# Squares by halves in the projections of the first block, and the identity and the mask cast on GpSimd

## The chip, the cores and the metric

The kernel runs on 8 cores of one Trainium2 chip. Every core runs the same program on its own stretch of the sequence, and no core waits for another. The metric is the device time of one execution, in microseconds (us), of the slowest core.

## The reference

x has 2,048 tokens of 128 channels. Three blocks follow one another, each behind a layer norm and each added to x: a local-attention transformer of two layers (window 64, 8 heads of 64) weighted 0.5, a causal attention of 16 heads of 8, and the local transformer again. The change lies in the first of the three. One of its layers begins so:

```
qkv = h @ wqkv                       # 128 -> 3 * 512
q, k, v = jnp.split(qkv, 3, axis=-1) # then 8 heads of 64 each
q = l2norm(q) * qs                   # t / clip(norm(t), 1e-12), per head
k = l2norm(k) * ksc
q, k = rotary_xpos(q, k)
sim = jnp.einsum('bhwid,bhwjd->bhwij', bq, bk)   # window and the one before
sim = jnp.where(mask, -jnp.finfo(sim.dtype).max, sim)
```

## The kernel before

The program is written with a block of instructions for each engine, in a fixed order, and semaphores between them. `ffn_block(which)` is the local transformer: `which == 0` is the first block, with all N = 16 tiles of 128 tokens on each core, and `which == 1` the last, with only the core's own 3 tiles. Between them stands `causal_block`. `which == 0` runs two layers, L = 0 and 1. A layer has a projection phase, an attention phase (16 steps, one a tile) and an MLP phase (4 groups of 4 tiles).

In the projection phase of the first block each tile i goes through this loop:

- TensorE, `project(i)` (L1028): two products of 512 columns, q and k, into two neighbouring PSUM banks, `qk_bank(i)` and the next. There are three such pairs, so project(i) first waits for the semaphore `unit` of tile i - 3. Each fp32 product is two passes in the trace, so q and k are four. Then `project_v(i)` (L1034), two more passes. In both layers TensorE turns the next group of the input between tiles (`turn`, L1016), and in the last two tiles it turns k and q of tile 0 (`turn_qk`, L1057).
- ScalarE, `square(i)` (L855): one instruction squares both banks, 1,024 columns, into `sq[i % 2]` (the rooms of `pt` and `oT`). It waits for `qkv`, which the k product sends. Then `root_norms(i - 1)` (L830, L833), `out_v(i)` (L840, v out of PSUM) and, in the tiles in which TensorE turned a group, two copies `out_y` (L821, L822).
- VectorE, `sum_squares(i)` (L557), one sum over the 1,024 squares; `invert_norms(i - 1)` (L566) and `take(i - 1)` (L593), which multiplies q and k by the inverse norm, out of PSUM into `qk`, and sends `unit`.
- GpSimd rotates the first four tiles by itself (`cosine` L481, `sine` L348, sum L492) and later the cosine part of every tile; VectorE does the rest during attention (L348, L549).

Attention needs two constants in bf16: the identity (`K.identb`, 128 x 128) and the mask (`mask`, 128 x 2,048), both cast from fp32. The fp32 mask arrives in the room of `ta`, which is GpSimd's place for the cosine part, so GpSimd waits for both casts (`const_b`) before its first `cosine`. Before the change ScalarE makes the casts in tile 4 of layer 0, behind `out_v` and `out_y` (L889, L890).

GpSimd in layer 0 normalizes 8 tiles of x (`ln_apply`, L107), clears part of `kt` (L442), waits for the rotation tables (`rope_in`) and multiplies them by q_scale and k_scale (`scale_tables`, L438), and then waits for `const_b`.

Of the kernel before, what the change touches and what calls it, by code (L numbers as in the profile page):

```python
# [19 lines left out]
ACT = mybir.ActivationFunctionType  # L20
# [16 lines left out]
INNER = HEADS * DH  # L37
# [24 lines left out]
def past(eng, sem, value):  # L62

    if isinstance(value, int) and value <= 0:
        return
    eng.wait_ge(sem, value)
# [36 lines left out]
def ln_apply(eng, engine, K, S, n, tiles=None, done="ln_y"):  # L103

    eng.wait_ge(S["ln_rstd"], n + 1)
    for i in tiles or LN_TILES[n]:
        engine.tensor_scalar(K.y[:, i, :], K.x[:, i, :], K.mv[:, i, 0:1], K.rstd_at(i),  # L107
                             ALU.subtract, ALU.mult).then_inc(S[done], 1)


def ln_scalar(act, nc, K, S, n):

    tiles = LN_TILES[n]
    cut = slice(min(tiles), max(tiles) + 1)
    act.wait_ge(S["ln_var"], n + 1)
    nc.scalar.activation(K.sd[:, cut], K.vare[:, cut], ACT.Sqrt).then_inc(S["ln_sd"], 1)
# [32 lines left out]
TILE_BASE = [sum(TILES[:L]) for L in range(2 * DEPTH + 1)]  # L149
# [83 lines left out]
def ffn_block(nc, K, S, dram, which, given=None):  # L233
# [7 lines left out]
    NGR = N // G  # L241
# [8 lines left out]
    with ExitStack() as stack:  # L250
        def sb(name, shape, dt=F32):
            return stack.enter_context(nc.sbuf_tensor(f"{name}_{which}", shape, dt))
# [4 lines left out]
        mask = sb("mask", [P, N, P], BF16)  # L257
# [23 lines left out]
        rc, rs, maskf, shifts = given.rc, given.rs, given.maskf, given.shifts  # L281
# [7 lines left out]
        pt = sb("pt", [P, HEADS, P])  # L289
# [6 lines left out]
        ps = stack.enter_context(nc.psum_tensor(f"ps_{which}", [P, 8, 512], F32))  # L296
# [3 lines left out]
        sq = (pt[:, :, :].rearrange("p h t -> p (h t)"), oT_room[:, :])  # L300
        qt = qkt[:, 0:2 * INNER].rearrange("p (s b t) -> p s b t", s=2, b=INNER // P)

        kt = qkt[:, 2 * INNER:].rearrange("p (b s t) -> p b s t", s=2, b=INNER // P)
# [26 lines left out]
        def qk_bank(i):  # L330
            return 2 * (i % 3)
# [84 lines left out]
        def _(pool):  # L416
# [8 lines left out]
            nc.gpsimd.memset(zrow[:, :], 0.0).then_inc(S["z_set"], 1)  # L425
            if which == 0:
                ln_apply(pool, nc.gpsimd, K, S, 1, LN_POOL, "ln_y_pool")
            for l in range(DEPTH):
                L = DEPTH * which + l

# [89 lines left out]
        def _(dve):  # L520
# [13 lines left out]
            for l in range(DEPTH):  # L534
                L = DEPTH * which + l
# [14 lines left out]

                def sum_squares(i, p):
                    if which == 0:
                        dve.wait_ge(S["squares"], TILE_BASE[L] + i + 1)
                    else:
                        dve.wait_ge(S["square"][0], N * l + i + 1)
                        dve.wait_ge(S["square"][1], N * l + i + 1)
                    nc.vector.tensor_reduce(ss[:, i], sq[p].rearrange("p (h d) -> p h d", d=DH),  # L557
                                            AX_X, ALU.add).then_inc(S["sumsq"], 1)
# [253 lines left out]
        def _(act):  # L812
            ln_scalar(act, nc, K, S, 3 * which)
            for l in range(DEPTH):
                L = DEPTH * which + l
# [8 lines left out]
                def root_norms(g):  # L824
                    act.wait_ge(S["sumsq"], TILE_BASE[L] + g + 1)
                    act.wait_ge(S["floor_set"], which + 2)
                    past(act, S["inv_norm"], TILE_BASE[L] + g - 1)
                    if which == 0:

                        nc.scalar.activation(nrm[:, g % 2, :, 1], ss[:, g], ACT.Relu, bias=floor[:, 0:1]  # L830
                                             ).then_inc(S["above"], 1)
                        act.wait_ge(S["above"], TILE_BASE[L] + g + 1)
                        nc.scalar.activation(nrm[:, g % 2, :, 0], nrm[:, g % 2, :, 1], ACT.Sqrt, bias=floor[:, 1:2]  # L833
                                             ).then_inc(S["norms"], 1)
                        return
                    nc.scalar.activation(nrm[:, g % 2, :, 0], ss[:, g], ACT.Sqrt).then_inc(S["norms"], 1)

                def out_v(i):
                    act.wait_ge(S["v_mm"], TILE_BASE[L] + i + 1)
                    nc.scalar.copy(v[:, i + 1],  # L840
                                   ps[:, v_bank(i)].rearrange("p (h d) -> p h d", d=DH)).then_inc(S["v_out"], 1)
# [8 lines left out]
                                         ACT.Square).then_inc(S["square"][z], 1)  # L850

                def square(i):
                    act.wait_ge(S["qkv"], TILE_BASE[L] + i + 1)
                    past(act, S["sumsq"], TILE_BASE[L] + i - 1)
                    nc.scalar.activation(sq[i % 2], ps[:, qk_bank(i):qk_bank(i) + 2].rearrange("p b n -> p (b n)"),  # L855
                                         ACT.Square).then_inc(S["squares"], 1)

                def out_turned(i, p, z):


                    if not 0 <= i < N:
                        return
                    act.wait_ge(S["tq" if z == 0 else "tk"], TILE_BASE[L] + i + 1)
                    past(act, S["scores"], 2 * (TILE_BASE[L] + i - (z == 0)))
                    nc.scalar.copy(kt[:, :, p, :] if z else qt[:, p], ps[:, kq_bank(i, z)].rearrange("p (c t) -> p c t", t=P)  # L865
                                   ).then_inc(S["qt" if z == 0 else "kt"], 1)
# [7 lines left out]
                for i in range(N):  # L874
                    if which == 0:
                        if i == 0 and l == 0:
                            ln_scalar(act, nc, K, S, 1)
                        square(i)
                        if i > 0:
                            root_norms(i - 1)  # L880
                        if i >= N - 2:
                            out_turned(0, 0, N - 1 - i)
                        out_v(i)
                        if l + 2 <= i < NGR + 1:
                            out_y(i - 1)
                        if l == 0 and i == NGR:
                            act.wait_ge(S["ident_in"], 16)
                            act.wait_ge(S["consts"], 48)
                            nc.scalar.copy(K.identb[:, :], K.ident[:, :]).then_inc(S["const_b"], 1)  # L889
                            nc.scalar.copy(mask[:, :, :], maskf[:, :, :]).then_inc(S["const_b"], 1)  # L890
                    else:
                        if i == 0:
                            square_half(0, 0)
                        square_half(i, 1)
                        if i + 1 < N:
                            square_half(i + 1, 0)
                        if i < N - 1:
                            root_norms(i)
                        if i == 1:
                            out_v(0)  # L900
                            out_v(1)
# [95 lines left out]
        def _(pe):  # L997
            pe.wait_ge(S["ident_in"], 16)
            for l in range(DEPTH):
                L = DEPTH * which + l  # L1000
# [18 lines left out]
                def project(i):  # L1019
                    p = i % 2  # L1020
                    pe.wait_ge(S["ht"], 2 * (GROUP_BASE[L] + i // G + 1))

                    if which == 0:
                        past(pe, S["unit"], TILE_BASE[L] + i - 2)
                        if i == 2 and l > 0:
                            pe.wait_ge(S["y_mlp"], TILE_BASE[L])
                    for z in range(2):
                        mm = nc.tensor.matmul(ps[:, qk_bank(i) + z, :], yT[:, P * i:P * (i + 1)],  # L1028
                                              wqkv[:, INNER * z:INNER * (z + 1)], start=True, stop=True)
                    mm.then_inc(S["qkv"], 1)  # L1030

                def project_v(i):
# [170 lines left out]
                for i in range(N):  # L1203
                    project(i)
                    if which == 0 and i >= N - 2:
                        turn_qk(0, N - 1 - i)
                    if which == 0:
                        project_v(i)
                    if which == 0 and l + 2 <= i < NGR + 1:
                        turn(L, i - 1)  # L1210
# [62 lines left out]
                for g in range(NGR):  # L1273
                    pe.wait_ge(S["hT"], 2 * (GROUP_BASE[L] + g + 1))
                    pe.wait_ge(S["hT_first"], L + 1)
                    for c, (h0, hc) in enumerate(CH):
                        u = NC_ * g + c
                        past(pe, S["gate"], NC_ * GROUP_BASE[L] + u - 1)
                        for half in range(2):
                            mm = nc.tensor.matmul(ps[0:hc, 2 * (u % 2) + half, 0:W],  # L1280
                                                  w1[:, half * HID + h0:half * HID + h0 + hc],
                                                  hT[:, W * g:W * (g + 1)], start=True, stop=True)
# [577 lines left out]
SEMS = """first_zero consts rope_in const_b  # L1860
w_qkv scaled kt_zero w_o w_mlp exchanged v_zero z_set st_in
tp ht qkv v_mm squares v_out sumsq qk_out norms norm_max floor_set inv_norm raw_rot
unit above cos_part sin_part o_norm to rot tq tk qt kt scores neg_max exps ptr pt pv row_sum ot wo_mm y_attn
hid_ones h_first h_first_tp hT_first h_stat h_aggr h_var h_sd h_rstd h_norm h_tp hT w1_mm gelu gate w2_mm y_mlp
x_first x_in ident_in x_attn x_ffn stored ln_stat ln_aggr ln_var ln_sd ln_rstd ln_y ln_y_pool
c_w c_in c_batt c_zero c_ones c_bias c_tp c_turned c_qkv c_biased c_cos c_sin c_rot c_hi c_qs c_ks c_lo c_v
# [82 lines left out]
```

## Time and profile before

| | |
|---|---|
| time of 2 runs, us | median 759.13 (757.13 to 761.12) |
| the profiled execution, us | 756.18, with a span of 754.4 from first to last instruction on its slowest core, core 6 |
| spans of cores 0 to 7, us | 744.0, 748.8, 752.7, 752.9, 753.3, 752.7, 754.4, 745.7 |
| mean granted TensorE clock of cores 0 to 7 | 0.974, 0.970, 0.949, 0.949, 0.946, 0.947, 0.963, 0.972 |
| busy share of core 6's span | TensorE 88%, VectorE 66%, ScalarE 63%, GpSimd 26% |

The trace is of one execution. In it the projection phase of layer 0 stretches from 13.75 to about 71 us, and that of layer 1 from 215.4 to about 264 us. The busy share over the whole span says little here, since the phases have different limits; the prediction reads the two projection phases and what stands right behind them.

### The profile page before, as it was taken

How to read it: one execution, taken by the hardware profiler on the slowest of the kernel's cores; microseconds unless marked ns; L12 is line 12 of the kernel's file. 1: busy time of each engine (PE TensorE's matmuls, PEld its weight loads, DVE VectorE, ACT ScalarE, POOL GpSimd, SP SyncE). 2: the span in 40 equal slices, each digit the busy share in tenths (PEclk: the TensorE clock that was granted, in tenths of full speed). 3: DMA queues.
4: the chain of work that ended last, by engine and by line, in shares of the span. 5: the costliest groups of instructions: out<-in, count | busy, mean ns of one | idle time of the engine just before them, and what ended most of it. 6: DMA issues, size and time to landing. Idle time of an engine off the chain costs nothing. (4 is left out here: it accounts for less than half of the span.)

```text
span 754.4 us, 15490 instructions; the slowest of 8 cores (744.0 to 754.4 us)
## 1 busy us (share of the span) xinstructions
PE 666.8 (88%) x5699; PEld 442.7 (59%) x5699; DVE 497.0 (66%) x1112; ACT 477.8 (63%) x1253; POOL 195.3 (26%) x142
## 2 busy tenths in 40 slices
PE   3998899998989979999897777799999998888886
PEld 1334688885643368888555655445555545566465
DVE  2788888656458888874657898587877601633733
ACT  1868698984357779998533354556565686383573
POOL 0597645100419534320000330000000000540510
PEclk9999999999999999999899878799999999899999
DMA  3701233333010033333000500000000000040120
GB/s 105 220 1 56 59 87 103 95 103 126 1 29 0 0 98 84 101 87 86 2 0 1 162 4 1 1 0 1 1 1 1 1 1 1 1 131 15 45 69 11
DMA packets 27307, 35.71 MB, mean 47 GB/s; under 512 B 8456, under 2 KB 15840, under 8 KB 26592
## 3 DMA queue, kind: packets, MB, share of 16 engines
q1 hardware_dynamic: 27232, 34.71, 16.0%
q8 instruction: 46, 0.75, 0.4%
q14 instruction: 29, 0.24, 0.1%
HBM read 14.58 MB, written 0.20 MB: 20 GB/s over the span
## 5 line engine op out<-in xcount | busy, mean ns | idle before, releaser
L1552 DVE TENSOR_REDUCE c_mparts<-c_ps 128x1 f32<-128x512 f32 (+2 forms) x192 | 118.8, 654 | 37.2 <-PE c_ps L1739 21.6
L1646 ACT ACTIVATE c_pr<-c_ps 128x768 f32<-128x768 f32 (+2 forms) x128 | 93.4, 771 | 56.0 <-PE c_ps L1754 47.9
L927 ACT ACTIVATE sS<-ps,mx 128x128 f32<-128x128 f32 x304 | 107.0, 378 | 29.1 <-DVE mx L605 29.1
L481 POOL TENSOR_TENSOR ta<-qk,rc 128x1024 f32<-128x1024 f32 x32 | 75.5, 2360 | 100.5 <-DVE tb L348 80.9
L605 DVE TENSOR_REDUCE mx<-ps 128x4 f32<-128x512 f32 x76 | 48.9, 685 | 63.4 <-PE ps L1088 63.4
L1739 PE MATMUL c_ps<-c_kT,c_qmT 128*128 128x512 f32 (+2 forms) x192 | 83.7, 469 | 5.8 <-DVE c_vv L1469 3.8
L1028 PE MATMUL ps<-wqkv,sS 128*128 128x512 f32 x152 | 76.0, 628 | 9.5 <-DMA qks<-in_k_scale 5.8
L1754 PE MATMUL c_ps<-c_qT,c_kT 128*128 128x384 f32 (+2 forms) x256 | 70.4, 361 | 2.6 <-ACT c_qT L1636 1.7
L927 ACT ACTIVATION_READ_ACCUMULATOR sS<-ps,mx 128x1 f32 x304 | 66.0, 217 | 0.0
L1739 PEld LDWEIGHTS c_ps<-c_kT,c_qmT 128*128 128x128 f32 x192 | 39.0, 207 | 44.2 <-DVE c_mparts L1552 36.5
L1106 PE MATMUL ps<-ident,sS 128*128 128x128 f32 x304 | 48.8, 284 | 11.5 <-ACT sS L927 7.6
L1754 PEld LDWEIGHTS c_ps<-c_qT,c_kT 128*128 128x128 f32 x256 | 46.8, 195 | 18.6 <-ACT c_pr L1646 11.9
L1028 PEld LDWEIGHTS ps<-wqkv,sS 128*128 128x128 f32 x152 | 27.6, 197 | 49.8 <-issue 41.6
L1772 PE MATMUL c_ps<-c_pr,c_vv 128*32 128x384 f32 (+2 forms) x512 | 52.2, 480 | 0.0
L419 POOL MEMSET v<- 128x512 f32 x2 | 1.2, 598 | 189.0 <-DVE y_tok L107 188.7
L909 ACT COPY pt<-ps 128x512 f32<-128x512 f32 x76 | 49.4, 659 | 1.1 <-PE ps L1106 1.1
L1280 PE MATMUL ps<-qk,w 128*128 128x512 f32 (+1 forms) x96 | 48.0, 634 | 1.0 <-DVE qk L802 0.7
L1084 PEld LDWEIGHTS ps<-qkt 64*64 64x64 f32 x608 | 34.9, 137 | 19.3 <-issue 18.2
L1147 PE MATMUL ps<-wo,oT 128*128 128x128 f32 x304 | 41.5, 279 | 4.5 <-ACT oT L917 2.4
L1057 PE MATMUL ps<-ident,qk 128*128 128x128 f32 x304 | 42.2, 280 | 3.5 <-POOL qk L509 3.5
L1123 PE MATMUL ps<-ve,pt 128*64 128x64 f32 x608 | 43.5, 225 | 1.5 <-ACT oT L917 1.5
L1084 PE MATMUL ps<-qkt 64*64 64x128 f32 x608 | 43.3, 281 | 1.6 <-ACT qkt L865 1.6
(193 smaller groups left out, 1443.4 us busy)
## 6 DMA issues: line engine op xcount, KB each, us to landing
vs<-v SPq DMA_DIRECT2D x38, 256.0 KB, 2.3
ve<-v SPq DMA_DIRECT2D x76, 128.0 KB, 2.4
wqkv<-in_wqkv SPq DMA_DIRECT2D x4, 768.0 KB, 4.9
rc<-in_rope_cc SPq DMA_DIRECT2D x2, 1024.0 KB, 9.8
rs<-in_rope_s SPq DMA_DIRECT2D x2, 1024.0 KB, 12.6
w<-in_w SPq DMA_DIRECT2D x4, 341.0 KB
x_tok<-in_x SPq DMA_DIRECT2D x4, 256.0 KB, 11.4
ta<-in_local_mask SPq DMA_DIRECT2D x1, 1024.0 KB, 6.8
```

The costliest lines, as they stand in the source:

```text
L481: nc.gpsimd.tensor_tensor(by_head(ta[:, i % 2]), by_head(qk[:, i]), rc[:, i].rearrange("p z a d -> p z (a d)").rearrange("p z (o d) -> p z ...
L605: nc.vector.tensor_reduce(mx[:, p, 4 * z:4 * z + 4], ps[:, 2 + z].rearrange("p (j k) -> p j k", k=P), AX_X, ALU.max, negate=True).then_inc ...
L909: nc.scalar.copy(pt[:, 4 * z:4 * z + 4, :], ps[:, 4 + z].rearrange("p (h t) -> p h t", t=P)).then_inc(S["pt"], 1)
L927: nc.scalar.activation(prob[:, p, s, :], ps[:, 2 + z, j * P:(j + 1) * P], ACT.Exp, bias=mx[:, p, s:s + 1], accum_out=rsum[:, p, s:s + 1]). ...
L1028: mm = nc.tensor.matmul(ps[:, qk_bank(i) + z, :], yT[:, P * i:P * (i + 1)], wqkv[:, INNER * z:INNER * (z + 1)], start=True, stop=True)
L1084: nc.tensor.matmul(out[0:64, :].rearrange("p (w t) -> p w t", w=2), qt[r:r + DH, p, b, 0:64], windows[:, 1:3] if p else windows[:, 0:4:3], ...
L1106: mm = nc.tensor.transpose(ps[:, 4 + z, j * P:(j + 1) * P], prob[:, i % 2, 4 * z + j, :], K.ident[:, :])
L1552: nc.vector.tensor_reduce(mparts[:, n % 2, HG * j + h, part:part + 1], ps[:, max_bank(unit), 0:width], AX_X, ALU.max).then_inc(S["c_max"], 1)
L1646: nc.scalar.activation(pr[:, step % 2, 2 * pair:2 * pair + 2, off:], ps[:, 2 * (unit % 2):2 * (unit % 2) + 2, off:QW], ACT.Exp, scale=floa ...
L1739: mm = nc.tensor.matmul(out[:, 0:width], qmT[:, n, h, P * j:P * (j + 1)], kT[:, n, 512 * part:512 * part + width], start=True, stop=not la ...
L1754: mm = nc.tensor.matmul(out[:, off:QW], kT[:, n, P * kt:P * (kt + 1)], qT[:, n % 2, 2 * pair + a, off:], start=True, stop=True, skip_group ...
L1772: mm = nc.tensor.matmul(ps[SLOT * h:SLOT * (h + 1), ACC, off:QW], vv[:, kt, HG * g + h, :], pr[:, step % 2, h, off:], start=(kt == 0), sto ...
```

## The change

There are two parts.

1. `square(i)` of the first block becomes two instructions of 512 columns, one for q and one for k. The first waits for a new semaphore `q_mm`, which the q product of `project(i)` sends, and the second for `qkv` as before. Both send `squares`, and VectorE waits for twice the count. This holds for both layers. The last block (`square_half`) is not touched.
2. The two casts leave ScalarE and stand on GpSimd, ahead of the loop over the layers: behind its eight tiles of layer norm and ahead of clearing `kt` and scaling the tables.

```diff
--- before.py
+++ after.py
@@ -425,6 +425,10 @@
             nc.gpsimd.memset(zrow[:, :], 0.0).then_inc(S["z_set"], 1)
             if which == 0:
                 ln_apply(pool, nc.gpsimd, K, S, 1, LN_POOL, "ln_y_pool")
+                pool.wait_ge(S["ident_in"], 16)
+                pool.wait_ge(S["consts"], 48)
+                nc.gpsimd.tensor_copy(K.identb[:, :], K.ident[:, :]).then_inc(S["const_b"], 1)
+                nc.gpsimd.tensor_copy(mask[:, :, :], maskf[:, :, :]).then_inc(S["const_b"], 1)
             for l in range(DEPTH):
                 L = DEPTH * which + l
 
@@ -550,7 +554,7 @@
 
                 def sum_squares(i, p):
                     if which == 0:
-                        dve.wait_ge(S["squares"], TILE_BASE[L] + i + 1)
+                        dve.wait_ge(S["squares"], 2 * (TILE_BASE[L] + i + 1))
                     else:
                         dve.wait_ge(S["square"][0], N * l + i + 1)
                         dve.wait_ge(S["square"][1], N * l + i + 1)
@@ -850,10 +854,11 @@
                                          ACT.Square).then_inc(S["square"][z], 1)
 
                 def square(i):
-                    act.wait_ge(S["qkv"], TILE_BASE[L] + i + 1)
                     past(act, S["sumsq"], TILE_BASE[L] + i - 1)
-                    nc.scalar.activation(sq[i % 2], ps[:, qk_bank(i):qk_bank(i) + 2].rearrange("p b n -> p (b n)"),
-                                         ACT.Square).then_inc(S["squares"], 1)
+                    for z in range(2):
+                        act.wait_ge(S["qkv" if z else "q_mm"], TILE_BASE[L] + i + 1)
+                        nc.scalar.activation(sq[i % 2][:, z * INNER:(z + 1) * INNER], ps[:, qk_bank(i) + z],
+                                             ACT.Square).then_inc(S["squares"], 1)
 
                 def out_turned(i, p, z):
 
@@ -883,11 +888,6 @@
                         out_v(i)
                         if l + 2 <= i < NGR + 1:
                             out_y(i - 1)
-                        if l == 0 and i == NGR:
-                            act.wait_ge(S["ident_in"], 16)
-                            act.wait_ge(S["consts"], 48)
-                            nc.scalar.copy(K.identb[:, :], K.ident[:, :]).then_inc(S["const_b"], 1)
-                            nc.scalar.copy(mask[:, :, :], maskf[:, :, :]).then_inc(S["const_b"], 1)
                     else:
                         if i == 0:
                             square_half(0, 0)
@@ -1027,6 +1027,8 @@
                     for z in range(2):
                         mm = nc.tensor.matmul(ps[:, qk_bank(i) + z, :], yT[:, P * i:P * (i + 1)],
                                               wqkv[:, INNER * z:INNER * (z + 1)], start=True, stop=True)
+                        if which == 0 and z == 0:
+                            mm.then_inc(S["q_mm"], 1)
                     mm.then_inc(S["qkv"], 1)
 
                 def project_v(i):
@@ -1860,7 +1862,7 @@
 SEMS = """first_zero consts rope_in const_b
 w_qkv scaled kt_zero w_o w_mlp exchanged v_zero z_set st_in
 tp ht qkv v_mm squares v_out sumsq qk_out norms norm_max floor_set inv_norm raw_rot
-unit above cos_part sin_part o_norm to rot tq tk qt kt scores neg_max exps ptr pt pv row_sum ot wo_mm y_attn
+unit above q_mm cos_part sin_part o_norm to rot tq tk qt kt scores neg_max exps ptr pt pv row_sum ot wo_mm y_attn
 hid_ones h_first h_first_tp hT_first h_stat h_aggr h_var h_sd h_rstd h_norm h_tp hT w1_mm gelu gate w2_mm y_mlp
 x_first x_in ident_in x_attn x_ffn stored ln_stat ln_aggr ln_var ln_sd ln_rstd ln_y ln_y_pool
 c_w c_in c_batt c_zero c_ones c_bias c_tp c_turned c_qkv c_biased c_cos c_sin c_rot c_hi c_qs c_ks c_lo c_v
```

On ScalarE, around tile 4 of layer 0, each row is an instruction with the semaphores that it waits for. Before, `pt` and `oT` take the squares, `nrm` the norms, `v` the values and `sS` the turned input:

```order
27 L840 COPY v<-ps 128x512 [waits v_mm]
28 L821 COPY sS<-ps 64x512 [waits tp]
29 L822 COPY sS<-ps 64x511
30 L889 CAST identb<-ident 128x128 [waits consts,ident_in]
31 L890 CAST mask<-ta 128x2048
32 L855 ACTIVATE oT<-ps 128x1024 [waits sumsq,qkv]
33 L830 ACTIVATE nrm<-ss,floor 128x16 [waits inv_norm,floor_set,sumsq]
```

The same place after:

```order
32 L844 COPY v<-ps 128x512 [waits v_mm]
33 L825 COPY sS<-ps 64x512 [waits tp]
34 L826 COPY sS<-ps 64x511
35 L860 ACTIVATE oT<-ps 128x512 [waits q_mm,sumsq]
36 L860 ACTIVATE oT<-ps 128x512 [waits qkv]
37 L834 ACTIVATE nrm<-ss,floor 128x16 [waits inv_norm,floor_set,sumsq]
```

The casts are gone from between tiles 4 and 5, and the square of tile 5 is two instructions, the first of which waits for the q product alone.

On GpSimd, from the last tiles of the layer norm to the first rotation (`qkt` holds `kt`, `ta` the fp32 mask first and the cosine part later), before:

```order
12 L107 TENSOR_SCALAR y_tok<-x_tok,mv,rstd 128x128 x7
13 L442 MEMSET qkt 128x4x128
14 L438 TENSOR_TENSOR rc<-rc,qks 128x512 [waits w_qkv,rope_in]
15 L438 TENSOR_TENSOR rs<-rs,qks 128x512
16 L481 TENSOR_TENSOR ta<-qk,rc 128x1024 [waits scaled,unit,const_b,rope_in]
```

and after:

```order
12 L107 TENSOR_SCALAR y_tok<-x_tok,mv,rstd 128x128 x7
13 L430 CAST identb<-ident 128x128 [waits consts,ident_in]
14 L431 CAST mask<-ta 128x2048
15 L446 MEMSET qkt 128x4x128
16 L442 TENSOR_TENSOR rc<-rc,qks 128x512 [waits w_qkv,rope_in]
17 L442 TENSOR_TENSOR rs<-rs,qks 128x512
18 L485 TENSOR_TENSOR ta<-qk,rc 128x1024 [waits scaled,unit,const_b,rope_in]
```

The casts stand between the layer norm and the clearing of `kt`, so everything behind them on GpSimd comes after them.

## Rows read from the trace of the kernel before

**Rows 1.** Busy time by engine, granted clock and DMA share of stretches; core 6, then core 3.

```profile
core 6: us, PE busy (x) PEld busy (x) DVE busy (x) ACT busy (x) POOL busy (x), PEclk, DMA share, GB/s
...
34.50:45.90 11.40, 9.13 (x16) 3.57 (x17) 6.67 (x9) 7.39 (x13) 9.64 (x6) 0.85 0.00 1
...
232.80:262.00 29.20, 27.76 (x67) 10.96 (x66) 26.08 (x31) 20.55 (x42) 22.71 (x13) 1.00 0.00 0
...
core 3: us, PE busy (x) PEld busy (x) DVE busy (x) ACT busy (x) POOL busy (x), PEclk, DMA share, GB/s
34.50:45.90 11.40, 8.77 (x20) 3.31 (x19) 9.54 (x12) 7.92 (x16) 11.13 (x7) 1.00 0.00 1
```

**Rows 2.** Timeline of core 6: start us, length us, engine, line, operation; steady projection tiles.

```profile
49.96 1.95 PE L1028 MATMUL ps<-wqkv,sS 128*128 128x512 f32 x4
...
51.75 1.02 PE L1034 MATMUL ps<-wqkv,sS 128*128 128x512 f32 x2
...
51.95 1.02 ACT L855 ACTIVATE pt<-ps 128x1024 f32<-128x1024 f32 x1 [0.83 <-PE ps L1028]
...
53.01 1.22 DVE L557 TENSOR_REDUCE ss<-pt 128x16 f32<-128x1024 f32 x1 [0.23 <-ACT pt L855]
...
54.42 1.22 DVE L593 TENSOR_TENSOR qk<-ps,ss 128x1024 f32<-128x1024 f32 x1
...
55.79 1.96 PE L1028 MATMUL ps<-wqkv,sS 128*128 128x512 f32 x4
```

**Rows 3.** Timeline of core 6: the tiles around the two casts, first layer.

```profile
30.75 1.03 ACT L855 ACTIVATE pt<-ps 128x1024 f32<-128x1024 f32 x1
...
33.89 0.30 ACT L889 CAST identb<-ident 128x128 bf16<-128x128 f32 x1
34.09 1.89 ACT L890 CAST mask<-ta 128x2048 bf16<-128x2048 f32 x1
...
36.01 1.02 ACT L855 ACTIVATE oT<-ps 128x1024 f32<-128x1024 f32 x1
...
39.85 3.36 PE L1028 MATMUL ps<-wqkv,sS 128*128 128x512 f32 x4 [0.63 <-DVE qk L593]
...
43.25 1.02 ACT L855 ACTIVATE oT<-ps 128x1024 f32<-128x1024 f32 x1 [3.27 <-PE ps L1028]
```

**Rows 4.** Core 6, second layer: two squares in the timeline, then the group of v copies.

```profile
238.61 1.03 ACT L855 ACTIVATE oT<-ps 128x1024 f32<-128x1024 f32 x1 [1.10 <-PE ps L1028]
...
261.95 1.02 ACT L855 ACTIVATE oT<-ps 128x1024 f32<-128x1024 f32 x1 [0.62 <-PE ps L1028]
...
L840 ACT COPY v<-ps 128x512 f32<-128x512 f32 x10 | 5.7, 569 | 0.0
```

**Rows 5.** Timeline of core 6, GpSimd only: first layer.

```profile
20.37 6.35 POOL L107 TENSOR_SCALAR y_tok<-x_tok,mv,rstd 128x128 f32<-128x128 f32 x8 [18.90 <-DVE rstd L100]
26.67 0.53 POOL L442 MEMSET qkt<- 128x512 f32 x1
30.68 1.28 POOL L438 TENSOR_TENSOR rc<-rc,qks 128x512 f32<-128x512 f32 x1 [3.49 <-DMA rs<-in_rope_s]
...
36.12 2.35 POOL L481 TENSOR_TENSOR ta<-qk,rc 128x1024 f32<-128x1024 f32 x1 [2.92 <-ACT mask L890]
...
67.78 2.37 POOL L481 TENSOR_TENSOR ta<-qk,rc 128x1024 f32<-128x1024 f32 x1
```

**Rows 6.** Groups of instructions by shape, GpSimd: its one copy.

```profile
L1434 POOL COPY c_ks<-c_kbias 128x256 f32<-128x256 f32 x1 | 0.6, 643 | 0.6 <-DMA c_bproj<-in_b_proj 0.6
```

**Rows 7.** DMA issues: KB each, median us from issue to landing; the mask.

```profile
ta<-in_local_mask SPq DMA_DIRECT2D x1, 1024.0 KB, 6.8
```

**Rows 8.** Timeline of core 6: SyncE issues the constant behind the mask.

```profile
16.96 0.43 SPq L193 DMA_DIRECT2D shifts<-in_shifts  x1
```

**Rows 9.** Timeline of core 6, VectorE only: first steps of attention, first layer.

```profile
77.73 1.29 DVE L605 TENSOR_REDUCE mx<-ps 128x4 f32<-128x512 f32 x2 [2.46 <-PE ps L1088]
...
82.11 2.92 DVE L549 TENSOR_TENSOR qk<-ta,tb 128x1024 f32<-128x1024 f32 x1
```

## The prediction

> **What bounds the kernel now.** I read the two projection phases of the first block, since both parts of the change lie there. The busy times of stretches come first. In the steady part of layer 1's projections, 29.20 us, TensorE is busy for 27.76, VectorE for 26.08 and ScalarE for 20.55 [rows 1]. No engine is idle for long, and ScalarE, which the change loads and unloads, is the least busy of the three. So the limit must be a ring of waits, and the timeline shows it [rows 2]. TensorE starts q and k of a tile at 49.96. ScalarE's square waits for the end of k and starts at 51.95. VectorE's sum waits for the square and starts at 53.01. The inverse norms and `take` of the tile before stand behind it on VectorE, the take from 54.42 to 55.64. It frees the pair of banks for the tile after next, which TensorE starts at 55.79. The ring is 55.79 - 49.96 = 5.83 us for two tiles, 2.915 a tile. Layer 1 agrees: from 238.61 to 261.95 are 8 tiles, 2.918 each [rows 4].
>
> Then the place of the casts [rows 3]. From the square at 30.75 to the identity cast at 33.89 ScalarE has no gap: in the tiles with `out_y` it is itself the bound, at 3.14 us a tile. The casts hold it until 36.01. Behind them q and k of a later tile take 3.36 us in place of 1.96 [rows 2, 3], and the granted clock of that stretch is 0.85, which is a part of it at 1.2 GHz in place of 2.4. On core 3 the same stretch, with the same casts, is granted 1.00 [rows 1].
>
> **The casts leave ScalarE.** They cost it 36.01 - 33.89 = 2.12 us on the ring, on every core, and nothing stands there now. The low clock cost this core more: from the square at 36.01 to that of two tiles later, at 43.25, are 7.24 us [rows 3], and the ring takes 5.83 for two tiles, so 1.41. I take TensorE's idle time behind the casts for what let the clock fall, and count both: 3.5 us. The spans in the table say how much of that the metric sees. Core 3, without the fall, has 752.9 against core 6's 754.4; with 1.4 less to gain it ends level with core 6.
>
> **The casts on GpSimd.** Its layer norm ends at 20.37 + 6.35 = 26.7 us; the mask was issued just before 16.96 and took 6.8 to land, so by 23.8 [rows 5, 7, 8]. The shifts, which the cast also waits for, are smaller and issued right behind. Behind the casts stand the clearing of `kt` (0.53) and the scaling, which now waits for the tables until 30.68 and then takes 2 x 1.28; `cosine(0)` starts at 36.12, held by the mask cast for 2.92 [rows 5]. The trace has no cast on GpSimd. The cheapest near row is the memset, 0.53 for 512 columns, so 2.1 for the mask; the dearest is the layer norm's, 6.35 / 8 = 0.79 for 128, so 12.7. The nearest is its copy, 0.643 for 256 columns [rows 6], so 5.1, and 0.3 for the identity. I take 5.1: the casts end at 32.1, `kt` is cleared at 32.7, the tables are scaled at 35.2, and `cosine(0)` starts 0.9 us earlier than before. Hidden, cost 0. At 2.1 the tables stay the last wait and it is 2.9 earlier, which gains nothing, since TensorE first needs rotated tiles at the end of the phase. At 12.7 it is 6.7 late, which is a rival below.
>
> The Trainium skill (GPSIMD Engine Reference, 4.1 Engine selection) says that work with one input runs on GpSimd at roughly VectorE's line rate. VectorE sums 1,024 columns in 1.22 us [rows 2], so by that rule the mask would take an estimated 2.4 us, the casts would end well before the tables land, and the late rival would have no chance. No run here shows which.
>
> **The squares by halves.** The first half runs beside the k product, and the ring then holds only the second. ScalarE's copy of v, also 128 x 512 out of PSUM, takes 0.57 [rows 4], and I price a half so. Then the ring loses 1.02 - 0.57 = 0.45 and becomes 5.38, or 2.69 a tile. The next limits: TensorE's four passes of q and k take 51.75 - 49.96 = 1.79 to the start of v [rows 2], and six at that rate 2.68; VectorE has 1.41 from sum to take and 1.22 for the take, 2.6. All three meet at 2.7, so 2.69 holds and no more is to be had.
>
> Where it applies: in layer 0 the ten intervals from tile 4 to tile 14, in layer 1 the nine from tile 5 to tile 14. 19 x 0.225 = 4.3 us. The interval to tile 15 gains nothing: TensorE has the four transposes of tile 0 there as well. The last tile's own square ends 0.45 earlier behind its product, 0.9 in both layers. In the three tiles a layer in which ScalarE is the bound (2 to 4), two halves cost 2 x 0.57 - 1.02 = 0.12 more, -0.7 in all. Net 4.5. Bounds: 0 if something else holds 2.9, and 19 x 0.3 = 5.7 if VectorE's 2.6 were reached, and 3 us less than 4.5 if each new wait cost ScalarE another 0.1 on the ring. The increment of `q_mm` rides on a product that is there anyway.
>
> **The added wait.** Behind the first half on ScalarE stands only the second; what stood ahead, `out_v` of the tile before, still does. The first half never waits for more than the whole did.
>
> **Behind the phases.** ScalarE's last square leads through `root_norms`, the load of the table for Exp and the exps into attention; all shift together. GpSimd shifts by 0.9 only, while the others come 2.1 + 1.4 + 2.25 + 0.1 = 5.9 earlier. Its `cosine(4)`, 67.78 to 70.15 [rows 5], becomes 66.9 to 69.2, and VectorE's sines of that tile, which end at 77.73 - 2.46 = 75.27, come to about 68.1 to 69.4. They collide: a VectorE addition that ran beside a `cosine` took 2.92 [rows 9] for what is about 1.2 alone. But VectorE is idle for 2.46 us right behind [rows 9], and that covers it. Cost 0.
>
> The Trainium skill (GPSIMD Engine Reference, 8. Key points) names this contention: GpSimd shares its SBUF interfaces with VectorE instructions that have two SBUF inputs. By it sums and takes are not slowed by the casts, as they read one tensor from SBUF; the trace agrees as far as the sums beside the rotation go, 1.22 us [rows 2].
>
> **The sum.** 2.1 + 1.4 + 4.5 = 8.0 us. Against the profiled execution that is 756.18 - 8.0 = 748.2. The median of the two runs is 759.13, 3.0 above the profiled one, so I expect 759.13 - 8.0 = 751.1 us, 1.1% less.
>
> **The rivals.**
> 1. TensorE holds 2.9. It is busy for 27.76 of 29.20 [rows 1], 2.78 a tile. Against it: its ends are modelled, and starts in a row give 2.68. Then halves give nothing but -0.7 + 0.9, and the gain is 3.7: 755.4.
> 2. GpSimd is late. With a cast of 12.7, tile 3 is rotated about 6.7 later than before, at 71.9 in place of 65.2 (67.78 less the scaling of 2.56 [rows 5]), while VectorE wants to start the sines at 68.1; 3.8 late less 2.46 idle is 1.3, and collisions of about 1.7 in the next steps come on top: a gain of 5.0, 754.1.
> 3. More falls away. The mean granted clock of core 6 is 0.963 over its span, so it falls elsewhere too; if the shift spares it one more such fall in each layer, 1.4 each, and VectorE's 2.6 a tile, 19 x 0.06, give 8.0 + 2.8 + 1.2 = 12.0: 747.1.
> 4. Slower. The mask cast on GpSimd is far dearer than any row. VectorE's stall before the first sines is the cast less 11.4 us (26.7 + 0.3 + cast + 0.53 + 2.56 against 36.12, then 65.2 against 68.1 + 2.46). It eats the gain of 8.0 from 19.4 us on, 9.5 ns a column against 6.2 in the dearest row [rows 5]. At 22 us: 759.13 + 2.6 = 761.7. Only the absence of a row speaks for it.
>
> **How the numbers follow.** Forecast 0.68, TensorE 0.14, late GpSimd 0.06, more 0.08, slower 0.04. The range of 746.0 to 757.0 holds rivals 1 to 3 and the spread of the two runs, 2 us to each side. A change by over 2%, 15.2 us, is about what a measurement of this kernel can tell from none. The forecast and rivals 1, 2 and 4 lie within; only the far ends of 3 and 4 reach out. Faster 0.02, within 0.97, slower 0.01.
>
> **What would show it.** Right: squares of 0.57 in pairs, the first starting before k ends, and tiles at 2.7 us; no gap between tiles 4 and 5 of layer 0, with the clock at 1.00 there; casts done on GpSimd before about 32, `cosine(0)` before 36. Wrong: tiles still at 2.9 with TensorE waiting for nothing; a wait of VectorE for GpSimd before the first sines; the clock low somewhere in the phases.

## The result and the profile after

The changed kernel takes 752.09 us (median of 14 runs) against 761.12 of 13 runs before beside it, a ratio of 0.989 with a 95% interval of 0.9856 to 0.9923; a second set gave 0.9898 (0.9854 to 0.9942). Some executions of either kernel run slower as a whole, at a lower clock on one half of the chip; the ratios here and below leave them out, the medians do not. The forecast was 751.1 from 759.13, a ratio of 0.989. Per engine little has changed (the page of the slowest core, core 0; busy us, share of the span, instructions):

```profile
span 749.0 us, 15522 instructions; the slowest of 8 cores (736.5 to 749.0 us)
...
PE 668.0 (89%) x5699; PEld 446.2 (60%) x5699; DVE 496.8 (66%) x1112; ACT 480.4 (64%) x1283; POOL 197.2 (26%) x144
```

The span of the slowest core is a matter of the granted clock as well, so most readings below are of stretches that hardly depend on it. From the start of the first square to the end of the last, by the rows of ScalarE's squares on each core:

| | layer 0 | layer 1 |
|---|---|---|
| before | 46.16 or 46.17 on four cores, 46.64 on core 0, 47.6 to 47.9 on three | 45.62 or 45.63 |
| after | 41.90 to 41.92 on seven cores, 43.45 on core 0 | 43.74 to 43.76 |

In layer 1 the first half starts 1.12 us behind its q product (206.51 - 205.39 on core 6), and the whole square before started 1.92 behind it (217.34 - 215.42), so 0.80 is to be added there: the phase is 45.63 - 43.75 + 0.80 = 2.68 us shorter. In layer 0 ScalarE was still busy with the layer norm's root when the first product ended, in both kernels, so the difference stands as it is: 46.17 - 41.92 = 4.25, and 1.5 more on a core that had the low clock. The mean over the eight cores' spans fell from 750.6 to 742.3.

A steady tile pair on core 0, layer 0, as in [rows 2] (start us, length us, engine, line, operation; the square is L860 now, the sum L561, the take L597):

```profile
42.30 1.95 PE L1028 MATMUL ps<-wqkv,sS 128*128 128x512 f32 x4
...
43.49 0.60 ACT L860 ACTIVATE oT<-ps 128x512 f32<-128x512 f32 x1 [0.42 <-PE ps L1028]
...
44.29 0.60 ACT L860 ACTIVATE oT<-ps 128x512 f32<-128x512 f32 x1 [0.20 <-PE ps L1028]
...
44.92 1.22 DVE L561 TENSOR_REDUCE ss<-oT 128x16 f32<-128x1024 f32 x1 [0.19 <-ACT oT L860]
44.95 1.88 PE L1028 MATMUL ps<-wqkv,sS 128*128 128x512 f32 x4
...
46.33 1.22 DVE L597 TENSOR_TENSOR qk<-ps,ss 128x1024 f32<-128x1024 f32 x1
...
46.67 1.02 PE L1036 MATMUL ps<-wqkv,sS 128*128 128x512 f32 x2
...
47.70 1.95 PE L1028 MATMUL ps<-wqkv,sS 128*128 128x512 f32 x4
```

The q half starts 1.19 behind its product's start and runs beside the k product. The k half starts at 44.29, the sum 0.63 later in place of 1.06, and the ring from 42.30 to 47.70 is 5.40 us, 2.70 a tile. Before it was 5.83.

Where the casts stood, on the same core, as in [rows 3] (L826 is the last `out_y` copy):

```profile
32.39 0.58 ACT L826 COPY sS<-ps 64x511 f32<-64x511 f32 x1
...
32.99 1.09 ACT L860 ACTIVATE oT<-ps 128x512 f32<-128x512 f32 x2
...
36.89 1.95 PE L1028 MATMUL ps<-wqkv,sS 128*128 128x512 f32 x4 [0.39 <-DVE qk L597]
...
38.38 1.10 ACT L860 ACTIVATE oT<-ps 128x512 f32<-128x512 f32 x2 [1.09 <-PE ps L1028]
```

The squares of tile 5 follow the copy at once. From them (32.99) to the squares of two tiles later (38.38) are 5.39 us; before they were 7.24 on core 6.

GpSimd on core 0, as in [rows 5]:

```profile
18.19 6.35 POOL L107 TENSOR_SCALAR y_tok<-x_tok,mv,rstd 128x128 f32<-128x128 f32 x8 [16.72 <-DVE rstd L100]
24.49 0.29 POOL L430 CAST identb<-ident 128x128 bf16<-128x128 f32 x1
24.73 1.90 POOL L431 CAST mask<-ta 128x2048 bf16<-128x2048 f32 x1
26.56 0.53 POOL L446 MEMSET qkt<- 128x512 f32 x1
29.11 1.27 POOL L442 TENSOR_TENSOR rc<-rc,qks 128x512 f32<-128x512 f32 x1 [2.02 <-DMA rs<-in_rope_s]
30.34 1.28 POOL L442 TENSOR_TENSOR rs<-rs,qks 128x512 f32<-128x512 f32 x1
31.86 2.37 POOL L485 TENSOR_TENSOR ta<-qk,rc 128x1024 f32<-128x1024 f32 x1 [0.23 <-POOL rs L442]
```

The mask cast takes 1.90 us. It was priced at 5.1, and even the lower bound of 2.1 was above it. The casts are done at 26.6, GpSimd waits for the tables until 29.11, as it did for them before, and the first cosine starts 0.23 behind the scaling.

Busy times of two stretches on core 6, as in [rows 1] (us; then busy time and instructions of each engine; granted clock; DMA share and rate):

```profile
core 6: us, PE busy (x) PEld busy (x) DVE busy (x) ACT busy (x) POOL busy (x), PEclk, DMA share, GB/s
32.00:43.00 11.00, 10.60 (x25) 4.11 (x24) 10.45 (x13) 8.68 (x22) 10.71 (x7) 1.00 0.00 1
226.00:250.00 24.00, 23.94 (x61) 10.15 (x62) 22.80 (x27) 18.96 (x44) 19.05 (x11) 1.00 0.00 1
```

The stretch after the old place of the casts has a clock of 1.00, where core 6 had 0.85. In layer 1 TensorE is busy for 23.94 of 24.00 us by the modelled ends of its products; that this is no floor at 2.70 a tile is shown by the halved takes below.

### The profile page after: what moved, and what is told of

Same layout as the page of the kernel before. It is cut to its first block and busy times, and to the rows that moved or that the text cites. A ratio compares the mean times of both kernels' runs of the same rounds, so it can differ in the third digit from the quotient of the medians.

```text
span 749.0 us, 15522 instructions; the slowest of 8 cores (736.5 to 749.0 us)
## 1 busy us (share of the span) xinstructions
PE 668.0 (89%) x5699; PEld 446.2 (60%) x5699; DVE 496.8 (66%) x1112; ACT 480.4 (64%) x1283; POOL 197.2 (26%) x144
## 5 line engine op out<-in xcount | busy, mean ns | idle before, releaser
L1282 PE MATMUL ps<-qk,w 128*128 128x512 f32 (+1 forms) x96 | 49.9, 654 | 0.4
L1149 PE MATMUL ps<-wo,oT 128*128 128x128 f32 x304 | 43.3, 287 | 4.4 <-ACT oT L917 2.4
L1108 PEld LDWEIGHTS ps<-ident,sS 128*128 128x128 f32 x304 | 33.8, 142 | 18.3 <-ACT sS L927 10.8
## 6 DMA issues: line engine op xcount, KB each, us to landing
rc<-in_rope_cc SPq DMA_DIRECT2D x2, 1024.0 KB, 10.1
```

The lines of the kernel that those rows point to most:

```text
L1108: mm = nc.tensor.transpose(ps[:, 4 + z, j * P:(j + 1) * P], prob[:, i % 2, 4 * z + j, :], K.ident[:, :])
L1282: mm = nc.tensor.matmul(ps[0:hc, 2 * (u % 2) + half, 0:W], w1[:, half * HID + h0:half * HID + h0 + hc], hT[:, W * g:W * (g + 1)], start=Tr ...
```

## The experiments

**One part alone: the casts.**

```diff
 ln_apply(pool, nc.gpsimd, K, S, 1, LN_POOL, "ln_y_pool")
+pool.wait_ge(S["ident_in"], 16)
+pool.wait_ge(S["consts"], 48)
+nc.gpsimd.tensor_copy(K.identb[:, :], K.ident[:, :]).then_inc(S["const_b"], 1)
+nc.gpsimd.tensor_copy(mask[:, :, :], maskf[:, :, :]).then_inc(S["const_b"], 1)
 ...
-if l == 0 and i == NGR:
-    act.wait_ge(S["ident_in"], 16)
-    act.wait_ge(S["consts"], 48)
-    nc.scalar.copy(K.identb[:, :], K.ident[:, :]).then_inc(S["const_b"], 1)
-    nc.scalar.copy(mask[:, :, :], maskf[:, :, :]).then_inc(S["const_b"], 1)
```

> Only the casts move to GpSimd; the squares stay whole. Measure: from the start of the first square to the end of the last, on every core. Before: 46.2 us in layer 0 on five cores (47.6 to 47.9 on the three with a low clock behind the casts), 45.63 in layer 1. My theory (the casts stood on the ring of waits for 2.1 us, and the idle time of TensorE behind them let the clock fall on some cores, 1.4 more): layer 0 44.05 on all eight cores with none at a low clock there, layer 1 unchanged at 45.63, the whole time 2 to 3.5 us less, ratio about 0.996. Rival (the casts were hidden, and all of the gain is the halves'): layer 0 stays at 46.2, ratio 1.000.

Layer 0 came to 44.03 to 44.07 on all eight cores, layer 1 to 45.62 to 45.65. The ratio was 0.9965 (0.9941 to 0.9989). So the casts stood wholly on the ring: 46.17 - 44.04 = 2.13 us, and no core had a low clock there.

**The other part alone: the halves**, with both casts left on ScalarE (the changed kernel without the second part of the change).

> Only the squares go by halves; ScalarE keeps the casts in tile 4 of layer 0. Theory (the ring of two tiles loses the first half's time): layer 1 43.75 from the first square's start to the last one's end, as in the changed kernel, layer 0 41.9 + 2.1 = 44.0, and 1.4 more on cores with a low clock behind the casts; squares every 2.70 us from tile 7 on; the whole time 4.5 to 6 us less, ratio about 0.993. Rival (halves help only once the casts are gone, because ScalarE's backlog passes on): layer 0 46 or more and layer 1 43.75, ratio 0.996.

Layer 0 came to 44.02 to 44.07 on four cores and 45.57 to 45.74 on four, layer 1 to 43.75 to 43.79; the ratio was 0.994 (0.9914 to 0.9967). The halves do not depend on the casts being gone: in layer 0 each part gives 2.13 us, and 46.17 - 2.13 - 2.13 = 41.91 is what both give together. Four cores had the low clock behind the casts again.

**The halves without their early start.**

```diff
-act.wait_ge(S["qkv" if z else "q_mm"], TILE_BASE[L] + i + 1)
+act.wait_ge(S["qkv"], TILE_BASE[L] + i + 1)
```

> The changed kernel, but the square of the q half too waits for the k product, so both halves run behind it. Theory (only the early start pays; the second instruction costs about 0.07): the ring is 5.40 + 0.49 = 5.9 us for two tiles, squares every 2.95, layer 1 about 46 us from the first square's start to the last one's end, layer 0 about 44.5, the time 4 to 5 us above the changed kernel, 0.996 of before. Rival (the gain is that ScalarE frees each bank and the sum starts sooner in some other way, not the overlap): layer 1 stays near 43.75 and the time near the changed kernel's 0.989.

Layer 0 took 45.30 to 45.35, layer 1 46.81 to 46.85, and the ratio was 1.001 (0.9985 to 1.0034): the early start is all of the gain. The cost of the second instruction was expected too low. With the first half held back, both phases are longer than with whole squares, 46.8 against 45.6 in layer 1 and 45.3 against the 44.04 of the casts alone in layer 0, where about 46 and 44.5 and a ratio of 0.996 were expected. The ring on core 1, layer 1:

```profile
236.06 1.95 PE L1028 MATMUL ps<-wqkv,sS 128*128 128x512 f32 x4 [0.39 <-DVE qk L597]
...
238.12 1.09 ACT L860 ACTIVATE oT<-ps 128x512 f32<-128x512 f32 x2 [1.11 <-PE ps L1028]
...
239.23 1.22 DVE L561 TENSOR_REDUCE ss<-oT 128x16 f32<-128x1024 f32 x1 [0.56 <-ACT oT L860]
...
240.65 1.22 DVE L597 TENSOR_TENSOR qk<-ps,ss 128x1024 f32<-128x1024 f32 x1
...
242.02 1.52 PE L1028 MATMUL ps<-wqkv,sS 128*128 128x512 f32 x3 [0.39 <-DVE qk L597]
```

From 236.06 to 242.02 are 5.96 us, 0.13 more than before. Both halves lie on it, 1.09 in a row against 1.02 for the whole. So a second instruction costs 0.07 here, where the prediction had 0.12; the rest is a later start of the pair behind the products, 2.06 against 1.99, and of the sum behind the pair.

**A late cast.** The mask cast made eight times on GpSimd, 15.5 us in all, and then three times, 5.7 us (`again` is a semaphore of its own):

```diff
+for n in range(7):    # 2 in the second kernel
+    nc.gpsimd.tensor_copy(mask[:, :, :], maskf[:, :, :]).then_inc(S["again"], 1)
+    pool.wait_ge(S["again"], n + 1)
 nc.gpsimd.tensor_copy(mask[:, :, :], maskf[:, :, :]).then_inc(S["const_b"], 1)
```

> The changed kernel with GpSimd's mask cast made eight times in a row, so some 15 us in place of 1.9: the late cast of the prediction's second and fourth rivals. Theory (my price: VectorE's sines of tile 4 wait for GpSimd's rotated tile 3 once the cast takes over about 11 us): GpSimd's first cosine starts about 12 us later than in the changed kernel; the two projection phases are unchanged at 41.9 and 43.75; the stretch between them is 3 to 5 us longer; the ratio to before about 0.994. Rival (GpSimd's lateness is still hidden, or reaches back into the projections through the turned tiles): 0.989 unchanged, or layer 0's projections longer than 41.9.

The projections stayed at 41.9 and 43.75, but for one core at 43.45 in layer 0 (see the low clock below). The stretch from the last square of layer 0 to the first of layer 1, 147.6 to 151.7 in the changed kernel, became 158.9 to 162.7, and the mean of the cores' spans 754.8, where the kernel before has 748.8 in the executions beside it on the same chip. So my price was far too low: some 11 us where 3 to 5 were expected. GpSimd and then VectorE on core 2:

```profile
24.41 13.63 POOL L432 CAST mask<-ta 128x2048 bf16<-128x2048 f32 x7
38.10 1.89 POOL L434 CAST mask<-ta 128x2048 bf16<-128x2048 f32 x1
...
43.17 2.35 POOL L488 TENSOR_TENSOR ta<-qk,rc 128x1024 f32<-128x1024 f32 x1 [0.23 <-POOL rs L445]
...
73.44 1.26 POOL L445 TENSOR_TENSOR rs<-rs,qks 128x512 f32<-128x512 f32 x1
74.78 2.34 POOL L488 TENSOR_TENSOR ta<-qk,rc 128x1024 f32<-128x1024 f32 x1
```

```profile
64.63 1.22 DVE L600 TENSOR_TENSOR qk<-ps,ss 128x1024 f32<-128x1024 f32 x1
74.83 3.43 DVE L348 TENSOR_TENSOR tb<-qk,rs 128x512 f32<-128x512 f32 x2 [8.98 <-POOL rs L445]
78.19 1.27 DVE L612 TENSOR_REDUCE mx<-ps 128x4 f32<-128x512 f32 x2
```

VectorE's sines of tile 4 (74.83) wait 8.98 us for GpSimd's second group of scaled tables (73.44, L445), which stands behind the rotated tile 3 on GpSimd. `rotate_sine` waits for `scaled` too, and I had counted only `rot`. They then run beside a cosine (74.78) and take 3.43 us. The same place in the changed kernel, core 6:

```profile
64.11 1.23 DVE L597 TENSOR_TENSOR qk<-ps,ss 128x1024 f32<-128x1024 f32 x1
65.26 1.28 DVE L348 TENSOR_TENSOR tb<-qk,rs 128x512 f32<-128x512 f32 x2
67.52 1.29 DVE L609 TENSOR_REDUCE mx<-ps 128x4 f32<-128x512 f32 x2 [0.98 <-PE ps L1090]
...
76.22 1.28 DVE L609 TENSOR_REDUCE mx<-ps 128x4 f32<-128x512 f32 x2
```

The sines take 1.28, and VectorE then waits 0.98 for the scores, not the 2.46 on which the prediction leaned. The 2.46 [rows 9] was of a core whose TensorE was at the low clock there, granted 0.87 from 70 to 76 us and 0.78 behind. On core 0 of the same trace, granted 1.00, the wait was 0.99.

> The changed kernel with the mask cast made three times, 5.7 us in all, near the 5.1 that the prediction took. The run with eight showed VectorE's first sines waiting for the second group of scaled tables, which stands 2.5 us behind the rotated tile 3, and running 3.43 us beside a cosine in place of 1.28. Theory now: GpSimd falls 1.8 to 3.3 us behind the changed kernel (less what it waited for the tables), the scaled tables end within 1 us of the sines' start, the sines collide with the cosine, and the stretch between the phases grows by 1 to 3 us. Rival, the prediction as written (hidden, cost 0, with 2.46 us of idle time behind the sines): the stretch stays within 147.5 to 151 on all cores, and VectorE's first maxima come at the same distance behind the last square.

On core 1, whose granted clock was 1.00 up to 73 us and about 0.7 from there to 79:

```profile
65.09 1.22 DVE L600 TENSOR_TENSOR qk<-ps,ss 128x1024 f32<-128x1024 f32 x1
66.24 2.77 DVE L348 TENSOR_TENSOR tb<-qk,rs 128x512 f32<-128x512 f32 x2
68.93 1.28 DVE L612 TENSOR_REDUCE mx<-ps 128x4 f32<-128x512 f32 x2
...
79.00 1.28 DVE L612 TENSOR_REDUCE mx<-ps 128x4 f32<-128x512 f32 x2
```

The sines wait for nothing but collide, 2.77 in place of 1.28, and the additions behind them take longer than in the changed kernel too, 2.54 against 1.50 and 3.24 against 2.91. VectorE is busy from 66.24 to 79.00 nearly without a gap, 6.97 of the last 7.00 us, so the low clock of TensorE is not what holds it. From the take that ends the phase, VectorE's maxima of the third step come at 79.00 - 65.09 = 13.91 us in place of 76.22 - 64.11 = 12.11: 1.8 us. The stretch between the phases was 149.25 to 149.6 on six cores, 151.84 and 153.04 on two. Its few timed runs give no ratio.

**Where the clock is low.** Both kernels once more, for their traces.

> The kernel before once more, for the places where TensorE's granted clock falls. Theory (the low clock at the start of layer 0's attention, 0.75 in the trace before, and behind the casts comes with the kernel's own idle times there; the ones in the MLP phase and in the causal block come and go): attention's start is low on all cores again, three cores or so low behind the casts, the two projection phases at 46.2 or 47.8 and 45.63. Rival: which stretches are low differs from execution to execution throughout.

> The changed kernel once more. Theory: projections at 41.9 and 43.75 again on every core; the start of attention keeps the full clock on about half of the cores (in the first trace four of eight), since TensorE reaches it after a shorter idle time. Rival: it was chance, and the share of such cores is that of the kernel before.

The projections repeated: before 46.15 to 46.18 (five cores) or 47.73 (three) and 45.61 to 45.64, after 41.90 to 41.93 and 43.74 to 43.76, and again in the third trace of the changed kernel. Behind the casts the clock was low on 3 of 8 cores in each trace of before and on 4 of 8 with the halves alone, 10 of 24, and on none of the 72 (nine traces) with the casts on GpSimd. Ahead of the fall TensorE waits 1.55 us for the copy of v behind the casts and 0.63 for a take (core 6 of the first trace before). Core 0 has the same two waits and keeps the full clock, so they do not always bring it. Three of the 72 lost some 1.5 us in the third tile of layer 0 instead, core 0 of the changed kernel's first trace among them. The start of attention in layer 0 can be counted by the maxima of its second step, which begin 9.2 us (whole squares: 9.6) behind the start of the last square instruction at the full clock and 10.1 to 11.4 behind it at the low one. It was low on 7 and 7 of 8 cores before, on 5 with the casts alone, on 3 with the halves alone and on 4, 5 and 5 in the three traces after. Two cores of the first trace after:

```profile
core 6: us, PE busy (x) PEld busy (x) DVE busy (x) ACT busy (x) POOL busy (x), PEclk, DMA share, GB/s
...
70.00:76.00 6.00, 4.13 (x79) 3.22 (x78) 5.97 (x8) 3.67 (x13) 2.35 (x1) 1.00 0.28 74
...
170.00:185.00 15.00, 14.12 (x57) 7.56 (x56) 8.44 (x26) 8.37 (x12) 0.00 (x0) 1.00 0.00 1
...
core 2: us, PE busy (x) PEld busy (x) DVE busy (x) ACT busy (x) POOL busy (x), PEclk, DMA share, GB/s
...
70.00:76.00 6.00, 4.16 (x46) 3.07 (x46) 5.97 (x8) 3.94 (x13) 2.35 (x1) 0.78 0.31 86
...
170.00:185.00 15.00, 14.91 (x50) 7.93 (x50) 8.66 (x41) 5.68 (x8) 0.00 (x0) 0.81 0.00 0
```

Core 6 keeps 1.00 in both stretches, core 2 falls to 0.78 in a stretch of attention behind that step and to 0.81 in the MLP phase. The MLP phase was low on 0 and 3 cores before and on 4, 3 and 2 after.

**The take by halves too**, a version that the first experiments pointed to: the ring still holds a whole take, and the q bank could be free after half of it.

```diff
-nc.vector.tensor_tensor(qk[:, i]..., ALU.mult).then_inc(S["unit"], 1)
+for z in range(2):
+    nc.vector.tensor_tensor(by_heads(qk[:, i], z), raw_half(i, z), ...,
+                            ALU.mult).then_inc(S["unit" if z else "q_unit"], 1)
 ...
-past(pe, S["unit"], TILE_BASE[L] + i - 2)        # ahead of both products
+past(pe, S["q_unit"], TILE_BASE[L] + i - 2)      # ahead of the q product
+past(pe, S["unit"], TILE_BASE[L] + i - 2)        # ahead of the k product
```

> The changed kernel, and VectorE's take by halves as well: the q half frees its bank for the q product of the tile after next by a semaphore of its own, half a take earlier. Theory (the ring of waits at 5.40 us for two tiles is still what holds the steady tiles, with TensorE at most 2.58 to 2.65 a tile behind it and VectorE 2.6): the ring loses 0.55, TensorE or VectorE becomes the bound at about 2.63, layer 1 goes from 43.75 to about 43.1 us and layer 0 from 41.9 to about 41.2, the time about 1.3 us less, which the ratio hardly shows. Rival (VectorE's second instruction costs 0.08 a tile and VectorE is the bound already): layer 1 at 44 or more.

Layer 0 took 40.84 to 40.87, layer 1 42.33 to 42.38, both better than expected, and the ratio was 0.9914 (0.988 to 0.9949). A tile in layer 1, core 6:

```profile
234.11 0.60 ACT L860 ACTIVATE pt<-ps 128x512 f32<-128x512 f32 x1 [0.20 <-PE ps L1030]
...
234.69 1.29 DVE L598 TENSOR_TENSOR qk<-ps,ss 128x512 f32<-128x512 f32 x2
...
235.57 1.91 PE L1030 MATMUL ps<-wqkv,sS 128*128 128x512 f32 x4
...
238.18 1.91 PE L1030 MATMUL ps<-wqkv,sS 128*128 128x512 f32 x4
```

Each tile starts 2.61 us behind the last (235.57, 238.18), without the uneven pairs. Since the interval says nothing about which of the two is faster, both ran side by side:

> The changed kernel beside the one with halved takes, on one chip with the same runs of the kernel before. Theory: 0.989 of before, as measured; the two differ by 2.5 us in the projections (43.75 against 42.35 and 41.9 against 40.85) less up to 1.5 that the halved takes lose where the sines collide with GpSimd, so the halved takes are 0.1 to 0.3% lower, inside the intervals. Rival: the collision takes the whole of it and the changed kernel is as fast or faster.

> The changed kernel with VectorE's take by halves too, once more. Theory: projections at 40.85 and 42.35 us on every core, ratio to before about 0.987, a little below the changed kernel beside it. Rival: 0.991 as in the first set, no lower than the changed kernel.

The changed kernel had 0.9898 (0.9854 to 0.9942), the one with halved takes 0.9867 (0.9823 to 0.991). The projections are 1.07 and 1.41 us shorter on every core. Whether the whole is faster stays open: the intervals overlap. In layer 0 the phase now ends early enough for the sines to run into GpSimd's cosine: they took 1.66 to 2.85 us on 10 of 16 core executions and 1.28 or 1.29 on the others.

## Why the prediction was right, and where it was not

- **The casts off ScalarE.** Taken at 2.12, measured 2.13. That they cost this was read from the start of the identity cast to the next square, with ScalarE busy up to it: there was no slack to hide them.
- **The low clock behind them.** Taken at 1.41, measured 47.7 - 46.17 = 1.5, on three cores of eight. That the casts bring it is now shown as far as counts can: 10 of 24 with them, 0 of 72 without. That it is the idle time which does so stays argued. What does not hold is to count the whole 1.4 in the metric, as if the slowest core always had it: in the second trace of the kernel before the slowest core, core 0 with 754.4, did not (46.15). On such a core the two phases give 2.13 + 2.13 + 2.68 = 6.9 us.
- **The ring.** 5.38 was forecast and 5.40 measured. That the early start alone carries it is shown. Layer 0 gained 2.13 by it (2.3 by the working) and layer 1 2.68 (2.1). These 4.8 lie closer to the 4.5 than their parts do. The steady intervals up to tile 14 gave 1.76 (against the casts alone) and 1.82, where 2.25 and 2.03 were counted, and the last tile 0.13 where 0.45 was. The first tiles gained 0.25 and 0.73, where a cost of 0.36 a layer was counted: a second instruction costs 0.07 there, not 0.12, and the early start helps them as well, above all the first tile of layer 1. That the misses cancelled was luck.
- **"No more is to be had" at 2.69 a tile.** This step failed. I took TensorE's floor from the 1.79 us from q to v in [rows 2], in which TensorE had just waited; without a wait the same is 46.67 - 44.95 = 1.72 in the changed kernel, so 1.5 times that, 2.58, a tile. Halved takes reach 2.61.
- **The cast on GpSimd.** Mis-sized, 1.90 against 5.1, and below the lower bound of 2.1 that came from a memset. By the Trainium skill (GPSIMD Engine Reference, 4.1 Engine selection), one-input work is near VectorE's line rate; the trace agrees, 0.93 ns a column beside 1.19 for VectorE's sum. I left the price by that rule out of the sum, and the copy of a strided 256 columns misled me.
- **"Cost 0" behind a cast of 5.1.** This step failed, and only the cast's true length kept it from showing. At 5.7 us the collision costs 1.8. The cover I named, 2.46 us of idle time, was a product of the low clock and is 0.98 or 0.99 at the full one.
- **The price of a late GpSimd.** This failed by far. I had a stall of the cast less 11.4 us, so 4.1 at 15.5; measured were about 11. The sines wait for the scaled tables behind the rotated tile as well, and collide. The fourth rival, slower than before, would have come true well below the 19.4 us that it named: at 15.5 the stretch between the phases had grown by 11.4, more than the whole gain. Taking it to grow by 1 us for each us of cast, my estimate is some 12 us.
- **The sum.** 8.0 against 8.4 by the ratio of 0.989, whose interval reaches from 5.9 to 11.0, and against 8.3 in the mean spans of the two traces. The times can't tell 8.0 from the 6.9 of a core without the low clock. Of the 8.3, 4.7 (the mean over the cores) lie in layer 0's projections and 2.7 in layer 1's. The rest is of the size in which clock and runs differ, and I do not assign it. Of rival 3's further fall, the start of attention is low on fewer cores after (14 of 24 against 14 of 16), but one part alone already shifts that share, and so few traces leave open whether the change does it. The late halves, no faster than before, had it on 4 of 8.

## What to carry to other kernels

Where no engine is full and each waits a little, follow one tile from its first instruction to the one that reuses its buffer, and count that ring: cutting 0.43 us from a ring of two tiles gave 0.22 us a tile, while the added instruction cost next to nothing as long as it stood off the ring. With both halves on the ring the phases were 1.2 to 1.3 us longer than with whole squares. Take an engine's floor from rows in which it did not wait just before. When work is put on an idle engine, list every semaphore that later instructions wait on behind it, and check the cover for it at the full clock.

## What was not expected

- GpSimd casts 128 x 2,048 from fp32 to bf16 in 1.90 us, as long as ScalarE takes (1.89 [rows 3]), and its speed does not suffer beside VectorE's sums and takes.
- GpSimd and VectorE, each with two inputs from SBUF, slow each other. VectorE's sines took 3.43 us in place of 1.28 while the cosine that had started 0.05 ahead of them took 2.34 as ever. It goes the other way too, here on core 0 of the changed kernel:

```profile
81.26 1.71 DVE L553 TENSOR_TENSOR qk<-ta,tb 128x1024 f32<-128x1024 f32 x1
...
81.85 2.25 POOL L442 TENSOR_TENSOR rc<-rc,qks 128x512 f32<-128x512 f32 x1
...
82.89 3.44 DVE L348 TENSOR_TENSOR tb<-qk,rs 128x512 f32<-128x512 f32 x2
...
84.07 1.72 POOL L442 TENSOR_TENSOR rs<-rs,qks 128x512 f32<-128x512 f32 x1
```

  GpSimd's scaling, 1.27 and 1.28 in the projections, takes 2.25 and 1.72 beside VectorE's addition and sines. In both cases the instruction that started second is the one that was stretched. By the Trainium skill (GPSIMD Engine Reference, 8. Key points) the two share their SBUF interfaces for such instructions, and the trace agrees.
- At the full clock the projection phases of a kernel repeat to 0.05 us over eight cores and several chips, but for the 46.64 of one core before, while whole spans of the same trace differ by 12. A stretch between two marks told more here than the times of whole executions.
